# Routing ahead of the last solving, twenty block slots with paired semaphores, and half of the product stores on GpSimd's queue

### What is the reference?

```python
x = x + _L0_attn_a_ref(_layernorm(x, axis=-1), L0_attn_a_W_qkv, L0_attn_a_RF, L0_attn_a_W_out, L0_attn_a_b_out)
x = x + _L0_ffn_ref(_layernorm(x, axis=-1), L0_ffn_Wr, L0_ffn_W1, L0_ffn_W2)
x = x + _L0_attn_b_ref(_layernorm(x, axis=-1), L0_attn_b_w_qkvb, L0_attn_b_w_o, L0_attn_b_ln_g, L0_attn_b_ln_b)
x = x + _L0_ffn_ref(_layernorm(x, axis=-1), L0_ffn_Wr, L0_ffn_W1, L0_ffn_W2)

def _L0_ffn_ref(h, Wr, W1, W2):          # 8 experts, two per token
    g = jax.nn.softmax(h @ Wr, axis=-1)
    top2_w, top2_idx = jax.lax.top_k(g, 2)
    top2_w = top2_w / jnp.sum(top2_w, axis=-1, keepdims=True)
    hid = jax.nn.relu(jnp.einsum('bsh,ehf->bsef', h, W1))
    expert_out = jnp.einsum('bsef,efh->bseh', hid, W2)
    top2_out = jnp.take_along_axis(expert_out, top2_idx[..., None], axis=2)
    return jnp.sum(top2_out * top2_w[..., None], axis=2)
```

### What does the change do?

In VectorE's list `place(2)` stands ahead of the last solving rather than behind it, and `choose`, `place`, the table and the statistics of the later routes move earlier; TensorE and ScalarE take the steps of routes 4 to 7 earlier to match. In both expert layers a block has one of 20 slots instead of 12, two slots share a semaphore, and a fetch goes when both products of its pair of slots are stored. In the second layer the fetches of SyncE run further ahead of its loads of first weights. GpSimd sends a route's eight row stores in one run, where single sends stood between scatters. The filler rows behind each expert's region are stored one per block instead of eight at once. The loads of sequences 2 to 7 wait for the four loads of weight blocks at the start. Half of the 16 stores of each group's products are issued by GpSimd instead of SyncE, and the layer norm's offset is added to x by GpSimd.

```diff
-SLOTS, HID_SLOTS, W1_SLOTS, W1_AHEAD = 12, 4, 6, 4
+SLOTS, HID_SLOTS, W1_SLOTS, W1_AHEAD = 20, 4, 6, 4
 W1_LOADED = 40
 BLOCKS = 2 * TOKENS // P + EXPERTS - 1
 REGION = TOKENS + P
 UNUSED = EXPERTS * REGION
 ROW = DIM + 2
 NOWHERE = 2 * TOKENS
-A_FULL, A_TAILS = 40, 37
-B_FULL = (24, 40)
+A_FULL, A_TAILS = 40, 31
+B_FULL, B_TAILS = (24, 40), 32
...
+    def store_tail(self, sp, e):
+
+        if e == 0:
+            sp.wait_ge(self.tail_ready, 1)
+        end = sp.value_load(self.C["tail"][0:1, e:e + 1], min_val=e * REGION, max_val=e * REGION + TOKENS)
+        sp.dma_start(self.rows[bass.ds(end, P), :], self.C["filler"][:, :]).then_inc(self.filler_stored, 16)
...
+                    wait_apart(sp, weights.blk_in, 64, K.passed)
...
-                if j == A_TAILS:
-                    block_table.store_tails(sp)
+                if 0 <= j - A_TAILS < EXPERTS:
+                    block_table.store_tail(sp, j - A_TAILS)
...
-                elif 11 <= j < 11 + 2 * NT:
+                elif j == 10:
                     route_slot(LAST - 1)
-                    router.send_one(pool, LAST - 1, j - 11)
-                elif 20 <= j < 20 + 2 * NT:
+                    router.send(pool, LAST - 1)
+                elif j == 16:
                     route_slot(LAST)
-                    router.send_one(pool, LAST, j - 20)
+                    router.send(pool, LAST)
...
-                    block_table.part(dve, 0, 2)
+                    scale_last(t, par, 0)
                     block_table.part(dve, 0, 3)
-                    scale_last(t, par, 0)
                     scale_last(t, par, 1)
...
+    def of_pair(self, q, rounds):
+
+        whole = sum(j % SLOTS // 2 == q for j in range(BLOCKS))
+        return 16 * (self.n_use * whole + min(2 * rounds, whole))
 
 
 
     def fetch(self, sp, j):
         b, u = self.slot(j)
         row = sp.value_load(self.C["table"][0:1, 0, j:j + 1], min_val=0, max_val=UNUSED)
-        if b >= SLOTS:
-            sp.wait_ge(self.F["y_stored"][u], b // SLOTS * 16)
-        sp.dma_start(self.blk[:, u, :], self.rows[bass.ds(row, P), :]).then_inc(self.F["blk_in"][u], 16)
+        if j >= SLOTS:
+            sp.wait_ge(self.F["y_stored"][u // 2], self.of_pair(u // 2, j // SLOTS))
+        sp.dma_start(self.blk[u], self.rows[bass.ds(row, P), :]).then_inc(self.F["blk_in"][u // 2], 16)
...
+        pool.indirect_dma_start(self.parts, bass.IndirectOffsetOnAxis(self.blk[u][:, DIM + 1:ROW].bitcast(U32), 0),
+                                self.y[u], None, bounds_check=2 * TOKENS - 1, oob_is_err=False)\
+            .then_inc(self.F["y_stored"][u // 2], 16)
...
+        pe.wait_ge(self.F["blk_in"][u // 2], self.of_pair(u // 2, j // SLOTS + 1))
...
-            return (2 * m - 2, 2 * m - 1) if m in (1, 2) else None
+            return (2 * m - 2, 2 * m - 1) if m in (1, 2) else (4,) if m == NG - 1 else None
...
+                dve.wait_ge(S["scaled"], m + 1)
+                dve.wait_ge(S["shifted"], m + 1)
+                dve.tensor_tensor(x_group(m), x_group(m), res_of(m), ALU.add).then_inc(S["x_ready"], 1)
+
+        def store_products(eng, g, first):
+
+            wait_apart(eng, S["gram_read0"], (g + 1) * PAIRS, K.passed)
+            wait_apart(eng, S["gram_read1"], (g + 1) * PAIRS, K.passed)
+            if g > 0:
+                wait_apart(eng, S["coef_loaded"], g * 16, K.passed)
+            for b in range(first, BL, 2):
+                eng.dma_start(gd.rearrange("(j a b) s n -> j b s a n", j=2, b=T)[b // T, b % T],
+                              gram[b * T:(b + 1) * T, :, (b % 4) * T:(b % 4 + 1) * T, :, :]
+                              .rearrange("p a t k h -> p a (t k h)")).then_inc(S[f"gram_stored{first}"], 16)
...
-            for j in range(4):
-                ffn.load_w1(sp, j)
             wait_apart(sp, S["v_ready"], 16 * NG, K.passed)
             router.sent_all(sp, (2, 2))
+            loaded = [0]
+
+            def w1_until(n):
+
+                while loaded[0] < n:
+                    ffn.load_w1(sp, loaded[0])
+                    loaded[0] += 1
+
             for j in range(BLOCKS):
-                if j >= 4:
-                    ffn.load_w1(sp, j)
                 if j == B_FULL[0]:
+                    w1_until(B_FULL[0])
                     wait_apart(sp, block_table.table_ready, 2, K.passed)
                     router.sent_all(sp, (3, 3))
-                elif j == B_FULL[1] - 3:
-                    block_table.store_tails(sp)
                 elif j == B_FULL[1]:
+                    w1_until(B_FULL[1])
                     block_table.tails_stored(sp)
                     wait_apart(sp, block_table.table_ready, 3, K.passed)
                     router.sent_all(sp, (3, 3, 1, 1))
                 ffn.fetch(sp, j)
+                w1_until(min(max(j - 7, min(j + 1, W1_SLOTS)), W1_LOADED))
+                if 0 <= j - B_TAILS < EXPERTS:
+                    block_table.store_tail(sp, j - B_TAILS)
             ffn.stored(sp)
...
+            def shift(m):
+
+                pool.wait_ge(S["h_ready"], m + 1)
+                pool.tensor_tensor(x_group(m), x_group(m), C["ln_b"][:, :].unsqueeze(1).to_broadcast([P, T, DIM]), ALU.add)\
+                    .then_inc(S["shifted"], 1)
...
+            shift(0)
             ln.root(pool, C["minus_half"], 1)
+            store_products(pool, 0, 1)
+            shift(1)
             ln.root(pool, C["minus_half"], 2)
+            store_products(pool, 1, 1)
             ln.root(pool, C["minus_half"], 3)
             ln_out.root(pool, C["minus_half"], 0)
+            shift(2)
             root(0)
             root(1)
+            store_products(pool, 2, 1)
             send(0)
             ln_out.root(pool, C["minus_half"], 1)
+            shift(3)
             send(1)
             root(2)
             root(3)
+            store_products(pool, 3, 1)
+            send(2)
+            ln_out.root(pool, C["minus_half"], 2)
             for i in range(2 * NT):
                 if i == NT:
-                    ln_out.root(pool, C["minus_half"], 2)
-                router.send_one(pool, route(2), i)
-            send(3)
-            root(4)
+                    root(4)
+                router.send_one(pool, route(3), i)
             root(5)
+            ln_out.root(pool, C["minus_half"], 3)
+            send(4)
             for j in range(BLOCKS):
                 ffn.scatter(pool, j)
-                if j == 2:
-                    ln_out.root(pool, C["minus_half"], 3)
-                elif j == 8:
+                if j == 3:
                     root(6)
-                elif j == 14:
-                    root(7)
-                for r, first in ((4, 3), (5, 10), (6, 20), (7, 28)):
-                    if first <= j < first + 2 * NT:
-                        router.send_one(pool, route(r), j - first)
+                    for i in range(2 * NT):
+                        if i == NT:
+                            root(7)
+                        router.send_one(pool, route(5), i)
+                elif j == 11:
+                    send(6)
+                elif j == 18:
+                    send(7)
...
-                    elif m == NG - 1 and k == 12:
-                        routing(routes_of_mixing(2)[1], 2)
+                if m == NG - 1:
+                    routing(routes_of_mixing(2)[1], 2)
...
+                    if m == NG - 1:
+                        if p in (5, 6):
+                            routing(routes_of_mixing(m)[0], p - 5)
+                    elif routes_of_mixing(m):
...
-            routing(4, 0)
             ffn.turn(pe, 0)
             ffn.weights_loaded(pe)
             ffn.hidden(pe, 0)
-            routing(4, 1)
             pe.wait_ge(S["att_read"], NG)
             ffn.turn(pe, 1)
             for j in range(BLOCKS):
@@ -1769,11 +1801,11 @@
                 if j + 1 < BLOCKS:
                     ffn.hidden(pe, j + 1)
                 ffn.output(pe, j)
-                for r, at in ((5, (4, 5, 9)), (6, (17, 18, 20)), (7, (22, 23, 26))):
+                if j == 0:
+                    routing(4, 2)
+                for r, at in ((5, (2, 3, 7)), (6, (11, 12, 16)), (7, (19, 20, 22))):
                     if j in at:
                         routing(r, at.index(j))
-                if j == 2:
-                    routing(4, 2)
...
             solve(3, 0)
             choose(2)
+            place(2)
             for i in range(1, SOLVE_PARTS):
                 solve(3, i)
-            place(2)
+            choose(3)
             residual(2)
             output_statistics(2)
-            choose(3)
             build(3, 0)
+            place(3)
             build(3, 1)
             output_normalize(2)
-            place(3)
-            for i in range(BlockTable.PARTS):
-                block_table.part(dve, 0, i)
-            for i in range(3):
+            for i in range(2):
                 scale_and_add(dve, 2, i)
             route_statistics(4)
+            block_table.part(dve, 0, 0)
```

(111 more changed lines are left out.)

45 lines of the change are left out of this document (16 added, 29 removed).

### Where does the old version spend its time?

The page is one execution under the profiler, slowest core; times in us unless marked ns, Lnnn a source line. Parts: engine busy times, 40 slices in busy tenths (PEclk is TensorE's granted clock), DMA queues, the critical chain, the costliest instruction groups (busy, mean ns, idle before and its releaser), DMA issues.

```text
span 1112.6 us, 31824 instructions
## 1 busy us (share of the span) xinstructions
PE 969.7 (87%) x12175; PEld 718.9 (65%) x12175; DVE 556.8 (50%) x1923; ACT 528.2 (47%) x1047; POOL 328.5 (30%) x323
## 2 busy tenths in 40 slices
PE   5999999999899899769889899899981999786991
PEld 4446665566699899734435754684571689786990
DVE  3336355543665322045477387758737548541213
ACT  1453334433145555445655755666660465342550
POOL 1200332223236765300000010033000435775551
PEclk8999999999999999879999999899996999897996
DMA  9533422434022332240111201120125124253216
GB/s 235 163 77 78 98 53 54 90 95 97 28 54 76 90 83 68 64 100 3 37 42 42 79 1 41 24 77 21 41 62 188 42 67 120 88 149 91 71 52 229
DMA packets 83347, 88.01 MB, mean 79 GB/s; under 512 B 11663, under 2 KB 61668, under 8 KB 82688
## 3 DMA queue, kind: packets, MB, share of 16 engines
q1 hardware_dynamic: 71296, 66.16, 23.4%
q0 software_dynamic: 8640, 16.93, 4.7%
q10 hardware_dynamic: 3264, 2.88, 0.8%
HBM read 59.21 MB, written 27.64 MB: 78 GB/s over the span
## 4 chain that ended last, share of the span: by engine, by line
PE 36%; DVE 6%; issue 4%; ACT 4%; DMA 4%; POOL 2%; SPq 2%; POOLq 0%; DVEq 0%; ACTq 0%
PE b_ring L1673 8%; PE b_ring L1279 5%; PE b_ring L1290 5%; PE b_g L1694 4%; PE b_ring L1640 4%; PE b_g L1718 3%; PE b_s L1680 3%; ACT early L1835 2%; PE b_ring L1733 2%; SPq L1495 2%; DMA early<-expert_parts 1%; DVE b_kq L2023 1%; DMA b_coef<-gram_compact 1%; POOL expert_parts L1253 1%; POOL expert_rows L269 1%
## 5 line engine op out<-in xcount | busy, mean ns | idle before, releaser
L1673 PE MATMUL b_ring<-b_hT,b_qkT 128*128 128x512 f32 x256 | 120.8, 614 | 6.7 <-DVE b_kq L2023 6.7
L2023 DVE SCALAR_TENSOR_TENSOR b_kq<-b_exp,b_ring 128x512 f32<-128x512 f32 x128 | 83.7, 684 | 47.5 <-ACT b_exp L1821 45.8
L1253 POOL DMA_INDIRECT expert_parts<-phiqT,a_rn_wide x71 | 75.3, 1060 | 52.0 <-issue 26.4
L269 POOL DMA_INDIRECT expert_rows<-f_route_sent,f_route_place_id x64 | 62.3, 974 | 94.2 <-DVE f_route_place_id L225 50.9
L1821 ACT ACTIVATE b_exp<-b_ring 128x512 f32<-128x512 f32 x128 | 72.9, 605 | 32.6 <-PE b_ring L1673 21.6
L1253 POOL DMA_INDIRECT expert_parts<-b_v,b_hT x71 | 74.7, 1052 | 44.4 <-issue 25.6
L1673 PEld LDWEIGHTS b_ring<-b_hT,b_qkT 128*128 128x128 f32 x256 | 46.6, 192 | 62.0 <-issue 42.3
L269 POOL DMA_INDIRECT expert_rows<-g_route_sent,g_route_place_id x48 | 51.9, 1082 | 111.4 <-DVE g_route_place_id L225 98.6
L1279 PE MATMUL b_ring<-b_v,b_kq 128*128 128x128 f32 x568 | 80.0, 287 | 1.0 <-issue 0.8
L1290 PE MATMUL b_ring<-wide,b_v 128*128 x568 | 78.9, 285 | 0.0
L966 ACT ACTIVATE phik<-a_ring 128x512 f32<-128x512 f32 x64 | 38.2, 597 | 81.4 <-PE a_ring L811 81.4
(11 more groups left out here) (316 smaller groups left out, 1869.4 us busy)
## 6 DMA issues: line engine op xcount, KB each, us to landing
a_rn_wide<-norm_compact SPq DMA_DIRECT2D x28, 512.0 KB, 8.6
wide<-in_L_ffn_W SPq DMA_DIRECT2D x32, 256.0 KB, 5.7
b_kq<-in_L_ffn_W SPq DMA_DIRECT2D x20, 256.0 KB
a_rn_wide<-expert_rows SPq DMA_DIRECT2D x71, 65.0 KB
b_hT<-expert_rows SPq DMA_DIRECT2D x71, 65.0 KB
b_v<-expert_parts SPq DMA_DIRECT2D x8, 512.0 KB, 7.2
gram_compact<-wide SPq DMA_DIRECT2D x64, 64.0 KB
b_coef<-gram_compact SPq DMA_DIRECT2D x4, 1024.0 KB, 4.9
```

Of the source, the lines that this page charges most:

```text
L269: pool.indirect_dma_start(self.rows, bass.IndirectOffsetOnAxis(self.place_id[:, k, n:n + 1], 0), self.sent[:, n, k, :], None).then_inc(sel ...
L1253: pool.indirect_dma_start(self.parts, bass.IndirectOffsetOnAxis(self.blk[:, u, DIM + 1:ROW].bitcast(U32), 0), self.y[:, u, :], None, bound ...
L1673: pe.matmul(ring[n % 4][:, :], w, hT[:, g % 2, half * 512:half * 512 + 512], start=True, stop=True)\
L2023: dve.scalar_tensor_tensor(out=kq[:, p % 2, k // 2, (k % 2) * 512:(k % 2) * 512 + 512], in0=exps[:, n % EXPS, :], scalar=1.0, in1=ring[n % ...
```

### What were the times without the change?

| quantity | value |
|---|---|
| time, median of three runs | 1111.25 us |
| the profiled execution: time, span | 1114.34 us, 1112.6 us |
| TensorE busy | 969.7 us (87%) |
| VectorE, ScalarE, GpSimd busy | 556.8, 528.2, 328.5 us |
| TensorE busy in 820 to 860 us | 16.52 of 40 us, granted clock 0.76 |
| TensorE busy in 915 to 1090 us (second expert layer) | 152.12 us |
| TensorE's wait for a fetched block, first expert layer | 4.0 us, once |
| its other waits in the second expert layer: for the members of a route, for a route's normalized rows | 4.0, 2.6 us |
| GpSimd, one indirect store of products or of sent rows | mean 1.06, 0.97 us |
| starts of neighbouring indirect stores in the second expert layer | 1011.67, 1012.97, 1014.24 us |

### What did the forecast say?

TensorE was taken to bound the kernel except for a few waits; 15 (last mixing) + 2 (stores) + 5 (start) + 5 (first expert layer) + 9 (second) = 36 us gave 1075 us, with 1060 to 1091 holding it 8 times in 10.

### What happened to the run time?

The kernel now needs 3.8% less time.

The kernel after takes 1071.96 us (median of four, 1068.53 to 1073.62) against 1113.7 us for the kernel before on the same chip: a ratio of 0.9622 with a 95% interval of 0.9561 to 0.9683. The profiled execution has a span of 1071.5 us against 1112.6 us, 41.1 us less.

The account below looks back on a forecast made before the run.

Parts of the forecast that it names:

- The last mixing: After the last solving: TensorE's 23.7 us wait for route 2's places goes; mixing starts near 870, 15 us won.
- the start: At the kernel's beginning: TensorE waits 8.7 us for the weight blocks; 5 us of gain given.
- the first expert layer: In expert layer 1: the wait of 4.0 us and the slower clock behind it go, 5 us won.
- the second expert layer: In expert layer 2: 23 us could go, a new wait of about 14 us comes, so 9 us won.
- the stores: Product stores, half moved from SyncE to GpSimd at about 1.3 us each: 2 us won in all, on two groups.
- crowding on VectorE: Around the last solving: 2 us taken off the gain there, leaving 15 us won of 23.7.
- the new wait foreseen: Expert layer 2: GpSimd's sends delay scatter 19, hence block 38's fetch and block 31's first weights behind it; about 14 us.
- the 6.6 us for routing: In expert layer 2: TensorE's waits for routing, 6.6 us, could go.
- the term for the slow clock: In expert layer 2: some 3 us of slow clock could go.
- the term for the waits: In expert layer 2: TensorE's waits for blocks, 8.5 and 5.2 us, and 6.6 us for routing could go.

### Why was the prediction right, and which of its steps missed?

The forecast of 1075 us met 1071.96 us, but partly by errors that cancelled. Its terms came to 36 us and the trace shows 41.1. The last mixing, the start and the first expert layer with the sequence ahead of it brought 3.5, 3.6 and 6.4 us more than forecast; against them the second expert layer and the stores brought 2.1 and 0.8 us less, and stretches that had no term lost 5.5 us. The forecast also set out from 1111.25 us, where the kernel before had a median of 1113.7 us beside the runs of the change. That the total came out near was in part luck.

**The main cause.** The places of route 2 stood behind the last solving in VectorE's list, and TensorE stood 23.7 us for them with the rest of a mixing, a value projection and the last mixing behind it. With the places ahead of the solving, the last mixing starts 10.6 us behind the end of the solving in place of 29.1: 18.5 of the 41.1 us. Both directions were tried. With this line alone moved in the kernel before, the time fell from 1114.63 to 1096.2 us (ratio 0.9815, 0.9751 to 0.9879); with it alone moved back in the kernel after, the time was 1083.89 us (0.9733 of before, where the full change has 0.9622), the wait was back with 21.8 us, and 17.4 of the 18.5 us with it.

**The last mixing: right mechanism, size somewhat low.** The forecast said that TensorE would next meet the solution itself, 11 us behind the solving, which would have been 18 us; rounding and 2 us for crowding on VectorE made it 15. The way of the solution took 10.6 us and the crowding did not delay the spreading: VectorE did it at 847.40 us, as soon as the load of 4.21 us was in. Some of the 18.5 us went again, 1.8 us up to the second expert layer, and not in waits for ScalarE, which are 1.9 us there and were 2.0: TensorE was busy 27.31 us in place of 25.05. The first 128 products of the mixing took 3.55 us in place of 2.11, behind a wait of 3.9 us for the solution, and the granted clock averaged 0.94 in place of 1.00; routing steps that used to stand further back are now among this work.

**The start: under-sized, 5 us for 8.6.** The forecast counted the wait for the weight blocks, 8.7 us, and guessed that most of it would go. It fell to 1.5 us. It left out the clock behind it: the 32 matrix multiplications behind the wait took 5.98 us before and 3.81 after, and the granted clock averaged 0.72 and 1.00 of full speed in 12 to 30 us. With the x loads let go at once again, the wait was 9.1 us, the same instructions took 6.09 us, and all behind them came 9.7 us later. The Trainium skill, in "TensorE: Matmul & The Clock Gate", section "What's actually happening", says that the throttled state is the default and that activity releases it; the rows agree, with 0.50 of full speed (1.2 GHz) granted in 20 to 24 us, where the long wait of the kernel before ends, and 1.00 (2.4 GHz) in 14 to 18 us of the kernel after, behind the short one.

**The first expert layer and the sequence ahead of it: 5 us for 11.4.** The forecast knew the layer's one wait of 4.0 us and the slow clock behind it; both went, and the layer is 6.0 us shorter. The wait was for block 37, whose fetch SyncE issued at 387.5 us, right behind eight stores of filler rows that took it 8.1 us; the change stores these rows one per block. That this, and not the slots or the earlier sends, removed the wait was not tried by itself. The forecast overlooked that the last sequence's scaling also moved ahead of a part of the block table: TensorE's wait for it fell from 3.4 to 0.7 us, the output behind it took 7.7 us in place of 9.4, and 5.4 us were won in that stretch. This too was read from the two traces alone.

**The stores of products: about the right size, wrong reason.** The forecast gave them 2 us in all and said that GpSimd would need about 1.3 us for each direct store, as for an indirect one, so that halving the list saves little. It needs 0.58 us (eight in 4.62 us), and SyncE's list shrank from 9.64 to 6.58 us in the first group. But from the last issue to the issue of the load of coefficients it took 3.3 us in place of 2.4. From the first store's issue to the first use of the coefficients the first group took 14.8 us in place of 16.9. In the last group the sixteen issues took 10.3 us before (818.8 to 829.1, and not to 828.4 as the forecast read them) and the eight on SyncE 6.45 after, but from the last of them to the load it took 6.0 us in place of 2.3, which eats nearly all of this up. That stretch won 1.2 us, most of it between the issue of the load and the first use, where the places also stand in the way. The Trainium skill, in "Perfetto Trace Analysis", section "DMA Optimizations", says that balancing transfers across the engines that can issue them may help where generating the descriptors is the bottleneck. This trace agrees for the issue time; of the 3.1 us won there the first group kept two thirds, and of 3.9 us the last kept 0.2.

**The second expert layer: 9 us expected, 6.9 won; the new wait foreseen, its place and cause only half.** The forecast said that GpSimd's 32 sends would hold scatter 19, that the fetch of block 38 would wait for it, and that the first weights of block 31 stand behind that fetch, for 14 us. The trace shows the same knot one round earlier: the fetch of block 32 waits 10.5 us for scatter 13, and the first weights of block 25, behind that fetch and the next, come 12.5 us late; with smaller waits at the same instructions it is 15.6 us. The step that was weaker is the reason given, too much work ahead on GpSimd. With the sends spread between scatters, the fetch of block 24 waited 11.0 us for the last of them, and the weights of block 25 still came 8.4 us late, behind ten fetches 1.1 to 1.2 us apart, none of which waited for a scatter; the layer took 173.1 us in place of 163.7. With the weights moved six blocks ahead in SyncE's list and GpSimd's order as it was, TensorE waited 1.9 us for them, the layer took 152.8 us and the kernel 1057.83 us (ratio 0.9478 against 0.9622). So the main cause of the new wait is the order of SyncE's list: the kernel before had each block's first weights ahead of its own fetch, and the change put them, from block 24 on, behind the fetch of the block eight further on. GpSimd's run of sends delays the fetch, and the order hands the delay on to TensorE. The change left 10.9 us in this layer.

**Where the 6.9 us came from: not from less waiting.** The forecast expected 20.3 us of waits for blocks and routing and 3 us of slow clock to go. The waits for blocks went, 13.7 us, but of the 6.6 us for routing 2.7 stayed, and with the new wait TensorE's waits in the layer came to 20.6 us in place of 21.3. What changed is its busy time, 143.49 us in place of 149.96, at a mean granted clock of 0.96 in place of 0.92; about 1 us of it are routing steps that moved out of the layer. So the term for the slow clock was too small, and the term for the waits too large.

**What nobody's term held.** The slots themselves: with 12 in place of 20 and all else of the change, the kernel took 1156.2 us, 3.7% more than before the change, since fetches then stood 114.8 us for scatters in the second expert layer. No run shows what the slots win by themselves; the rest of the change does not pay without them. What each of the paired semaphores, the filler rows stored one by one and the offset added on GpSimd did was not tried.

### What carries over to other kernels?

When an engine waits for a small result, look where its producer stands in the other engine's program order before asking what it costs: moving 3 us of placing ahead of 20 us of solving was worth 18.5 us at the place and, as the only change, 18.4 us of the 41.7 by which the whole change cut the time. In a queue that carries two kinds of transfers, put the kind that is needed soonest ahead of the kind that can block, and keep its own distance; a deep prefetch of the one is of no use while the other stands behind it. Price a wait on TensorE with the slower clock behind it, not by its idle time alone.

### What did the runs show of the hardware that was not expected?

A direct store issued by GpSimd took it 0.58 us (32 of them, 562 to 706 ns), its indirect stores mostly 0.96 to 1.1 us with 0.30 us between them. SyncE, with a table value to read ahead of each fetch, came to one issue in 1.1 to 1.2 us, though each issue shows as only 0.34 us.

The memory layer, the same program in all of these, differed from trace to trace: from the first addition of products to the last copy it took 346.6 us in the kernel after (453.2 to 799.8), 341.7 with the places put back (452.9 to 794.6) and 338.8 with single sends (452.7 to 791.5). In windows of 348, 343 and 340 us over it the granted clock was 0.96, 0.96 and 0.98 of full speed, and TensorE's busy time 308.76, 308.77 and 302.90 us. So the second differs from the first in TensorE's idle time at the same clock, and the third in its busy time at a higher one. Differences of a few us between two totals are therefore no evidence here, and stretch by stretch is how these runs had to be read. Why the idle time and the clock differed stays open.
